# Rows of x in three places, early loads of w1 and w2, and rows turned by DMA at the seam to the second FFN

## What was changed

Rows of x for LN1 get three places instead of two, in memory that w1 and w2 do not use, so that GpSimd's first loads of w2 no longer wait for the last row of LN1. Three gens move ahead of FFN1, among the transposes of LN1; after that four follow in each of the seven blocks, with one more at the end, where before block 0 had two and the others five. The matmuls of FFN1's block 0 no longer stand between the transposes of LN1. LN2 and LN3 rows are turned by DMA transposes on the SyncE queue, from hrow straight into hT; the TensorE transposes and the PSUM copies of these 16 row tiles go away. At the seam the loads of q stand between the row loads, scales follow the first two q loads of a block, and in FFN2 VectorE expands 2, 4, 6 and then 7 pieces ahead of a block's evictions instead of 7.

```diff
-        GEN_N[_ob, _p] = (0, 0, 1, 1)[_p] if _ob == 0 else (1, 1, 1, 2)[_p]
+        GEN_N[_ob, _p] = 2 if (_ob, _p) == (6, 3) else 1
-_s = 0
+_s = 3
+XPLACE = [0, 1, 2, 0, 1, 2, 1, 2]
-    xrow = at("xrow", 2 * D, F32, 4, dyn)
+    xrow = [at("xrow0", D, F32, 4, 8320 + 32768), at("xrow1", D, F32, 4, 8320 + 49152),
+            at("xrow2", D, F32, 4, 8320 + 65536 + 20480)]
...
+            def row_transpose(l, j):
+                sync.wait_ge(ln_norm, NORM[l, j] + 1)
+                if l == 2:
+                    sync.wait_ge(pe_grp, GID["f1", 7, j] + 1)
+                else:
+                    sync.wait_ge(pe_grp, GID["at", j, 7] + 1)
+                sync.dma_start_transpose(
+                    out=hT[:, j * D:(j + 1) * D].rearrange("p (c t) -> p c t", t=128),
+                    in_=hrow[:, (l - 2) * D:(l - 2) * D + D]).then_inc(tr_ld[l - 2], 16)
...
             row_load(0)
+            q_load(64)
             row_load(1)
+            q_load(65)
+            sz_load(8)
             row_load(2)
-            sz_load(8)
-            q_load(64)
-            q_load(65)
-            row_load(3)
-            row_load(4)
+            row_transpose(2, 0)
+            row_transpose(2, 1)
+            for j in range(4):
+                row_transpose(3, j)
+                row_load(j + 3)
+                row_transpose(2, j + 2)
+            row_transpose(3, 4)
+            row_load(7)
+            row_transpose(2, 6)
+            row_transpose(2, 7)
+            row_transpose(3, 5)
             q_load(66)
-            row_load(5)
-            row_load(6)
-            row_load(7)
+            row_transpose(3, 6)
+            row_transpose(3, 7)
...
             w1_load(0)
-            mask_load(0)
-
-            g.wait_ge(ln_norm, NORM[1, 7] + 1)
             w2_load(1)
             w2_load(2)
             w2_load(3)
+            mask_load(0)
             w1_load(1)
...
             def h_ready(l, j):
+                if l > 1:
+                    t.wait_ge(tr_ld[l - 2], 16 * (j + 1))
+                    return
...
-            transposes(1, 0)
-            transposes(1, 1)
-            for i in range(4):
-                slots("f1", 0, 0, (0, 1), True, False, (8 * i, 8 * i + 8), 1)
-                transposes(1, 2 + i)
...
+            for j in range(4):
+                transposes(1, j)
+            gen(0)
+            transposes(1, 4)
+            transposes(1, 5)
+            gen(1)
+            transposes(1, 6)
+            transposes(1, 7)
+            gen(2)
+            for p in range(4):
+                slots("f1", 0, 0, (2 * p, 2 * p + 1), p == 0, p == 3, lnl=1)
+                for S in GEN_AFTER[0, p]:
+                    gen(S)
...
-                if ob < 7:
-                    for i in range(7):
-                        dequant(B + i)
+                ahead = min(2 + 2 * ob, 7) if ob < 7 else 0
+                for i in range(ahead):
+                    dequant(B + i)
                 for j in range(8):
                     evict_f2(ob, j)
                 if ob < 7:
-                    dequant(B + 7)
+                    for i in range(ahead, 8):
+                        dequant(B + i)
```

More of the change, by code:

```diff
@@ L72 @@
     NORM[_k] = len(NORM)
+XPLACE = [0, 1, 2, 0, 1, 2, 1, 2]
+XNTH = [XPLACE[:_j].count(XPLACE[_j]) for _j in range(NJ)]
 TRB = {}
-for _k in [(1, _j) for _j in range(NJ)] + [
-        (2, 0), (3, 0), (2, 1), (3, 1), (2, 2), (3, 2), (2, 3), (3, 3), (2, 4), (3, 4), (2, 5),
-        (2, 6), (3, 5), (2, 7), (3, 6), (3, 7)]:
+for _k in [(1, _j) for _j in range(NJ)]:
     TRB[_k] = 4 * len(TRB)
@@ L161, in build_nc @@
     cst_ms = sem1("cst_ms")
-    xr_ld = semn("xr_ld", 2)
+    xr_ld = semn("xr_ld", 3)
     sz_ld = sem1("sz_ld")
@@ L189, in build_nc @@
     ln_norm = sem1("ln_norm")
+    tr_ld = semn("tr_ld", 2)
     ac_st = sem1("ac_st")
@@ L276, in xrow_load @@
             def xrow_load(j):
[L277 to L280, removed]
+                if XNTH[j] > 0:
+                    before = max(i for i in range(j) if XPLACE[i] == XPLACE[j])
+                    sync.wait_ge(ln_norm, NORM[1, before] + 1)
+                sync.dma_start(out=xrow[XPLACE[j]][:],
+                               in_=xp[j * 128:(j + 1) * 128, :]).then_inc(xr_ld[XPLACE[j]], 16)
             def x_load(ob, j):
@@ L317, in _ @@
             xrow_load(0)
+            xrow_load(1)
             sz_load(0)
-            xrow_load(1)
             q_load(0)
+            xrow_load(2)
+            xrow_load(3)
             q_load(1)
-            xrow_load(2)
+            xrow_load(4)
             q_load(2)
+            xrow_load(5)
             q_load(3)
-            xrow_load(3)
+            xrow_load(6)
             q_load(4)
+            xrow_load(7)
             q_load(5)
-            xrow_load(4)
+            for j in range(4):
+                x_load(0, j)
             q_load(6)
             q_load(7)
[L331 to L335, removed]
             for ob in range(7):
                 B = ob + 1
-                sz_load(B)
                 q_load(8 * B)
                 q_load(8 * B + 1)
+                sz_load(B)
                 x_load(ob, 4)
@@ L374, in _ @@
                 if ob < 7:
+                    q_load(8 * B)
+                    q_load(8 * B + 1)
                     sz_load(B)
-                    for i in range(4):
-                        q_load(8 * B + i)
+                    q_load(8 * B + 2)
+                    q_load(8 * B + 3)
                 for j in range(8):
@@ L537, in f2_open @@
                 else:
-                    t.wait_ge(ev_d, 48)
-                    t.wait_ge(ev_a, 48)
+                    t.wait_ge(ev_d, 16)
+                    t.wait_ge(ev_a, 16)
                 q = 32 * (ob % 4)
@@ L562, in _ @@
             t.wait_ge(cst_ms, 2)
-            transposes(1, 0)
-            transposes(1, 1)
-            for i in range(4):
-                slots("f1", 0, 0, (0, 1), True, False, (8 * i, 8 * i + 8), 1)
-                transposes(1, 2 + i)
-            slots("f1", 0, 0, (2, 3), False, False, lnl=1)
+            for j in range(4):
+                transposes(1, j)
[3 more added lines that the diff above has]
+            gen(1)
             transposes(1, 6)
             transposes(1, 7)
[L571 to L576, removed]
+            gen(2)
[3 more added lines that the diff above has]
+                    gen(S)
             for ob in range(1, 7):
@@ L583, in _ @@
             slots("f1", 7, 7, (1,), False, False)
-            transposes(2, 0)
             t.wait_ge(at_ld, 16)
@@ L588, in _ @@
                 slots("f1", 7, 7, (j + 1,), False, False)
-                transposes(3, j - 1)
-                transposes(2, j)
                 attention(j)
             slots("f1", 7, 7, (6, 7), False, True)
-            transposes(3, 4)
-            transposes(2, 5)
             attention(5)
-            transposes(2, 6)
             attention(6)
-            transposes(3, 5)
-            transposes(2, 7)
             attention(7)
-            transposes(3, 6)
             for i in range(10):
@@ L606, in _ @@
                         f2_piece(0, i, j)
-                if i == 1:
-                    transposes(3, 7)
                 if i == 9:
@@ L681, in ln_norm_row @@
                         v.wait_ge(pe_tr, TRB[1, j - 2] + 4)
-                    src = xrow[:, (j % 2) * D:(j % 2) * D + D]
+                    src = xrow[XPLACE[j]][:]
                     out = hrow[:, h0:h0 + D]
                 else:
-                    before = (1, 6 + h_slot(l, j)) if j == 0 else (l, j - 1)
-                    v.wait_ge(pe_tr, TRB[before] + 4)
+                    if j == 0:
+                        v.wait_ge(pe_tr, TRB[1, 6 + h_slot(l, j)] + 4)
+                    else:
+                        v.wait_ge(tr_ld[l - 2], 16 * j)
                     src = row[:, (j % 3) * D:(j % 3) * D + D]
@@ L752, in _ @@
             ln1(1)
+            evict_t(1, 0)
+            ln1(2)
+            evict_t(1, 1)
             dequant(0)
-            evict_t(1, 0)
+            ln1(3)
+            evict_t(1, 2)
             dequant(1)
-            evict_t(1, 1)
-            ln1(2)
+            ln1(4)
+            evict_t(1, 3)
             dequant(2)
-            evict_t(1, 2)
+            mask_gen(0)
+            ln1(5)
+            evict_t(1, 4)
             dequant(3)
-            ln1(3)
+            ln1(6)
+            evict_t(1, 5)
             dequant(4)
-            evict_t(1, 3)
+            mask_gen(1)
+            ln1(7)
+            evict_t(1, 6)
             dequant(5)
-            ln1(4)
+            evict_t(1, 7)
             dequant(6)
-            evict_t(1, 4)
-            ln1(5)
+            mask_gen(2)
             dequant(7)
[L770 to L779, removed]
             for ob in range(7):
                 B = 8 * (ob + 1)
-                if ob > 0:
-                    dequant(B)
+                dequant(B)
                 for p in range(4):
@@ L788, in _ @@
```

(33 more changed lines are left out.)

## The program it belongs to

```python
# x: (1, 8192, 4096) f32; w1, w2, sparse_mask: 4096 x 4096; qweight: (4096, 32, 128) int32
def ffn(x):
    w = (qweight * scales + scaled_zeros).reshape(4096, 4096)
    return einsum('bsi,oi->bso', x, w) + bias
def attn(x):
    a = einsum('ds,td->st', w1, w2) * sparse_mask   # the mask keeps narrow bands
    y = einsum('bds,st->bdt', x, a) + b2
    return gelu(y, approximate=False)
x = x + 0.5 * ffn(layernorm(x))        # LN1, FFN1
x = x + attn(layernorm(x))             # LN2, attention
x = x + 0.5 * ffn(layernorm(x))        # LN3, FFN2
return x
```

## The kernel as it stood

| What | Value |
|---|---|
| profiled execution | 1823.93 us; span of its slowest core, 7: 1822.1 us |
| TensorE matmul busy | 1400.6 us (77%), 6944 instructions |
| VectorE busy | 833.3 us (46%) |
| ScalarE busy | 257.5 us (14%) |
| busy tenths of the DMA engines, 40 slices of 45.6 us | 8676969979969889799779242302466566665621 |
| busy tenths of TensorE, same slices | 0546749759579398496693588876948999999999 |
| moved by DMA | 338.24 MB, mean 186 GB/s |

### One profiled run, no edit

How to read it: one execution, slowest core, us unless ns; L and a number is a source line. 1 busy time by engine, 2 the same in 40 slices (tenths; PEclk the granted TensorE clock), 3 DMA queues, 4 the chain that set the end, 5 groups by cost and what they waited for, 6 DMA issues and landing times.

```text
span 1822.1 us, 18780 instructions; the slowest of 8 cores (1784.2 to 1822.1 us)
## 1 busy us (share of the span) xinstructions
PE 1400.6 (77%) x6944; PEld 666.9 (37%) x6944; DVE 833.3 (46%) x811; ACT 257.5 (14%) x439; POOL 61.7 (3%) x117
## 2 busy tenths in 40 slices
PE   0546749759579398496693588876948999999999
PEld 0223315325235144153351344443423444443433
DVE  2553252442332424423343544444766776676621
ACT  3444000000000000000000455445000000000000
POOL 1000001000000000000000000000000000000000
PEclk9768969979779699698797666855978999998888
DMA  8676969979969889799779242302466566665621
GB/s 238 176 231 144 197 179 213 210 189 209 218 187 218 194 212 199 206 205 211 199 208 303 75 157 93 144 41 93 162 222 239 193 238 216 242 211 186 228 93 46
DMA packets 80280, 338.24 MB, mean 186 GB/s; under 512 B 9472, under 2 KB 14480, under 8 KB 52544
## 3 DMA queue, kind: packets, MB, share of 16 engines
q1 hardware_dynamic: 43776, 207.64, 35.0%
q0 software_dynamic: 13376, 77.88, 24.5%
q10 hardware_dynamic: 23040, 51.52, 7.5%
HBM read 353.57 MB, written 51.51 MB: 222 GB/s over the span
## 4 chain that ended last, share of the span: by engine, by line
PE 55%; DMA 24%; DVE 10%; issue 6%; ACT 5%; SPq 0%; DVEq 0%; ACTq 0%
DMA qring<-qw 14%; PE psb L554 13%; PE psb L488 13%; DMA x_d<-xpc 8%; PE psg L554 7%; PE ptr L554 6%; PE psg L508 5%; DVE qring L639 5%; PE psb L522 5%; PE ptr L458 2%; DVE wring L650 2%; PE psb L471 2%; ACT hT L879 2%; ACT hrow L866 1%; ACT hrow L864 1%
## 5 line engine op out<-in xcount | busy, mean ns | idle before, releaser
L488 PE MATMUL psb<-wring,hT 128*128 128x512 bf16 x2048 | 505.4, 409 | 206.6 <-DVE wring L650 206.4
L639 DVE TENSOR_TENSOR qring<-qring,s_sb 128x2048 f32<-128x2048 int32 x128 | 292.9, 2288 | 426.1 <-DMA qring<-qw 426.1
L488 PEld LDWEIGHTS psb<-wring,hT 128*128 128x128 bf16 x2048 | 205.6, 103 | 499.2 <-issue 296.8
L650 DVE TENSOR_TENSOR wring<-qring,z_sb 128x2048 bf16<-128x2048 f32 x128 | 293.5, 2293 | 26.1 <-DVE qring L639 20.1
L554 PE MATMUL psb<-wring,hT 128*128 128x512 bf16 x1024 | 254.6, 402 | 0.0
L458 PE MATMUL ptr<-ident_bf,hrow 128*128 128x128 bf16 x768 | 79.1, 279 | 159.1 <-DVE hrow L693 87.6
L508 PE MATMUL psg<-w2t,w1t 128*128 128x400 bf16 (+4 forms) x1408 | 183.3, 292 | 11.8 <-DMA w1t<-w 7.2
L508 PEld LDWEIGHTS psg<-w2t,w1t 128*128 128x128 bf16 x1408 | 126.0, 100 | 71.1 <-issue 22.3
L554 PEld LDWEIGHTS psb<-wring,hT 128*128 128x128 bf16 x1024 | 101.5, 102 | 134.3 <-issue 60.0
L890 ACT ACTIVATE junk<-xpc 128x512 bf16<-128x512 f32 x56 | 35.4, 632 | 751.4 <-DVE xpc L713 748.9
L458 PEld LDWEIGHTS ptr<-ident_bf,hrow 128*128 128x128 bf16 x768 | 67.1, 127 | 175.3 <-issue 174.1
(11 more groups left out here) (56 smaller groups left out, 488.4 us busy)
## 6 DMA issues: line engine op xcount, KB each, us to landing
qring<-qw SPq DMA_DIRECT2D x128, 1024.0 KB, 7.8
w1t<-w POOLq DMA_DIRECT2D x32, 1024.0 KB, 20.6
w2t<-w POOLq DMA_DIRECT2D x32, 1024.0 KB, 13.1
xrow<-xp SPq DMA_DIRECT2D x8, 2048.0 KB, 13.6
x_d<-row ACTq DMA_DIRECT2D x8, 2048.0 KB, 7.1
ypc<-x_d SPq DMA_DIRECT2D x64, 256.0 KB, 6.5
y_out<-ypc ACTq DMA_DIRECT2D x64, 256.0 KB, 2.4
xpc<-xn SPq DMA_DIRECT2D x56, 256.0 KB, 13.3
```

The lines of the kernel that those rows point to most:

```text
L488: ins = t.matmul(psb[gs[k] % 4][:], hTc(j, c), wch(m, c % 4), start=False, stop=(c == NC - 1))
L639: v.tensor_tensor(qf, qi, s_sb[:].unsqueeze(1).to_broadcast([128, 4, 512]), op=ALU.mult).then_inc(dq_mul, 1)
L650: v.tensor_tensor(wring[:, w0:w0 + 2048].rearrange("p (c o) -> p c o", o=512), qf, z_sb[:].unsqueeze(1).to_broadcast([128, 4, 512]), op=AL ...
```

## On the chip

Faster: a run takes 7.5% less time than it did.

The changed kernel takes 1677.78 us, the median of ten executions, against 1824.0 us before: ratio 0.9246, 95% interval 0.92 to 0.9293. Executions in which one die ran at a lower clock are left out of the ratio.

The account below looks back on a forecast made before the run. It took FFN1 with the gens as bound by DMA and LN1 by a chain of single steps. Gains of 35 us early, 50 us from transposes and 25 us from order sum to 110 us, so 1715 us, range 1650 to 1810.

Parts of the forecast that it names:

- The seam: LN2 and LN3 row turning: 512 of 768 TensorE transposes go, 53 us, plus 20 us of PSUM copy waits; 50 us net.
- waits for normalization: TensorE's waits at the seam, 49 us before the change, were forecast to stay in part.
- waits for the DMA: At the seam each tile now waits for a DMA, about 7.8 us per transpose, mostly hidden behind the previous tile's attention.
- Slow transposes: At the seam: 20.6 us each, 16 in one queue make 330 us; seam grows about 100 us, giving 1865 us.
- DMA bounds FFN1, and early bytes pay: FFN1 with gens is DMA-bound, 0.88 busy from 200 to 900 us; moving w1 and w2 loads earlier gains 35 us.
- The slowing of LN1 that the prediction feared: In LN1, early loads slow the rows of x it waits for; counted within the 35 us gain, no separate size.
- The order at the seam and in FFN2: Loads of q put between the rows, and a smoother start of FFN2, were counted as 25 us gained.
- the 30 us of that load: At the seam the chain stands 30 us on one load of q queued behind row loads, against 7.8 us usually.

## Review

### Why the prediction was right

The forecast was 1715 us between 1650 and 1810, faster; the kernel takes 1677.78 us, 146 us less than before by the medians and 0.9246 by the ratio, which is 138 us. The main cause is the seam: the turning of the rows of LN2 and LN3 left TensorE and its PSUM copies. With TensorE turning them again, and all else as changed, the kernel took 1748.79 us (ratio 0.9639, 72 us more), and the attention went from 175 us back to 245, where it had been. The second cause is the early part: the last gen ends 41 us sooner, at 919 us in place of 960. With the parts put back one at a time the losses are 72 (the seam), 54 (the early part) and 30 us (the order of loads), 156 in sum against 138 gained; each is known to some 15 us, so the sum shows no more than that.

- **The seam was the term that was mis-sized.** The prediction counted 53 us of transposes and 20 us of waiting for copies, kept part of 49 us of waits for normalization, added waits for the DMA, and came to 50 us. The stretch from the first attention to FFN2 shrank by 81 us, and undoing it cost 72 us of the whole. With TensorE turning, transposes and the waits around them made 115 us of its time, and after the change its waits there are 47 us. The waits for normalization did not stay: TensorE's wait list of the seam names none. Before, TensorE had to stop for the turn of LN3's rows, which nothing needs until FFN2, and then for the turn of the next LN2 row, each in four groups over two PSUM banks. By DMA each turn takes 7.9 us at the median while TensorE is in the attention of another tile, and TensorE waited for a turned row only at the first, 26.6 us, and at one later place, 2.4 us. The prediction had no term for faster matmuls: the attention's own 480 took 76.8 us in place of 88.6 (medians over the cores), at a mean granted clock of 0.73 in place of 0.69 over the attention's stretch (core 3).
- **Slow transposes were the strongest way to the other side,** at 20.6 us each. They landed in 7.9 us, close to the 7.1 us of a load of q of the same 1 MB:

```profile
L317 SPq DMA_TRANSPOSE hT<-hrow x16: 4806/5338/25288, 953.4 to 1174.9; - x16
...
DMA to landing us min/median/max: 6.6/7.9/27.3
```

The Trainium skill says in "Advanced Engine Details and Errata", section X-Bar Transpose (TRN2), that transposes by DMA on this chip are as fast as regular DMAs; these two medians agree, to 0.8 us. The longest, 27.3 us, is the first, which shared the DMA engines with the 3 MB load of the attention's bands (27.9 us to landing); with the old order of loads, where that load had landed before it, the first took 7.7 us.
- **DMA bounds FFN1, and early bytes pay:** 35 us were counted, 41 measured at the last gen, and 54 us of the whole were lost with the old start put back. With w2 loaded only after LN1, and the three early gens moved into block 0, 29 of these 41 us went, while LN1's last reading of a row came 21 us sooner. The slowing of LN1 that the prediction feared is real, a row of x landing after 30.3 us in place of 13.6; but it is smaller than what the new start wins otherwise, and LN1's last reading begins at 138.5 us where before it was 149.3 (core 7). From 200 to 900 us the DMA share is 0.88 before and 0.87 after, so in both kernels the DMA engines are busy there nearly all the time. With the loads of w2 early the DMA share of the first 137 us is 0.96 and not 0.70, which is 36 us of work of the DMA engines done ahead of it. That the 29 us come from these bytes, and none from the place of the three gens, is argued and was not tried apart.
- **The order at the seam and in FFN2** was counted as 25 us. With the old order put back the kernel took 1704.24 us (ratio 0.9412, from 0.9336 to 0.9489), 30 us more, with some 15 us of doubt. Of that 12.5 us lie before the first attention, where a load of q took 31 us, and 9 us in FFN2. The prediction laid the 30 us of that load to the row loads ahead of it; the 3 MB load of the attention's bands ran beside it too (29.0 us), and in the kernel after, where the load of q goes out ahead of the bands, it still takes 12.8 us and not 7.8. The first turned row then runs beside the bands, for 27.3 us, which the prediction did not count.
- **What was given back:** FFN2 did not become shorter than before (507 us, then 513), although its order became better. With TensorE turning the rows it took 500 us. In the chain of waits of the kernel after, the loads of q for FFN2 stand behind the last transpose in SyncE's queue (SPq L317), and then loads and expansions alternate:

```profile
1174.93 5.98 SPq L317
1181.01 5.56 DMA qring<-qw
1186.66 2.30 DVE qring L656
1189.13 2.30 DVE wring L667
1191.50 5.49 DMA qring<-qw
```

VectorE's wait for the first of these loads stands in brackets in its timeline:

```profile
1186.66 2.29 DVE L656 TENSOR_TENSOR qring<-qring,s_sb 128x2048 f32<-128x2048 int32 x1 [11.86 <-DMA qring<-qw]
```

The place in qring for this load was free from about 1150 us, but the transposes of LN3's last two rows stood ahead of it until 1181. VectorE waited 11.0 to 17.2 us there on every core; with TensorE turning the rows none of its waits for a load of q from 1190 to 1300 us is longer than 2.7 us. That is about the 13 us between 500 and 513; a kernel with these loads ahead of the last transposes was not tried.

### What to carry to other kernels

Count a TensorE transpose not by its own busy time but with its waits: with TensorE turning the rows 44 us of transposes stood in 115 us of its time, for PSUM banks, copies and the row to turn, and where the DMA engines have room (a share of 0.27 at this seam) turns by DMA take most of that off TensorE, here down to 47 us of waits, 27 of them for the first row. Where a long stretch is bound by DMA, look for an earlier one in which the DMA engines are not full and move loads into it, even if the work there gets slower: here the early loads held LN1 up by 21 us and the gens ended 29 us sooner. In a queue that issues in order, put the load that is needed next ahead of bulk loads: 31 us became 12.8 us for one load of q. The same holds for transposes: the loads of q left behind the last two of them cost VectorE 12 us at the start of FFN2.

### What the runs showed of the hardware

A transpose by DMA is not cheap for the DMA engines, though it is quick. The page of the kernel after has far more small packets, here with the queue of SyncE:

```profile
DMA packets 146323, 354.94 MB, mean 212 GB/s; under 512 B 75520, under 2 KB 80528, under 8 KB 118592
...
q1 hardware_dynamic: 109824, 224.42, 44.4%
```

and with TensorE turning the rows:

```profile
DMA packets 80280, 338.24 MB, mean 194 GB/s; under 512 B 9472, under 2 KB 14480, under 8 KB 52544
...
q1 hardware_dynamic: 43776, 207.64, 37.0%
```

That is 66,048 packets under 512 B for 16 transposes, or 4,128 for each 1 MB. By the shares of that queue (0.444 of 1675.7 us and 0.370 of 1747.0 us) the transposes took some 98 us of all 16 engines, about 6 us each, an estimate. That is 5.8 us for a MB (98 us for 16.8 MB), where the queue's other traffic takes 3.1 (646 us for 207.64 MB), an estimate too. The seam had that room: its DMA share was 0.27 before (1023 to 1270 us) and 0.88 after (955 to 1130 us), but it has none left from 1000 to 1100 us, where the share, as the profile counts it, is 1.03 and 1.08 in two stretches of 50 us. SyncE's own queue is held by a transpose for 5.3 us at the median and 25.3 us at the first, where issuing a row load takes 0.3 to 0.9 us, so whatever stands behind a transpose in that queue starts that much later.
